# Sorting the experts of a mixture-of-experts stage on chip and giving each rank its own capacity

### Which function is being tuned?

```python
xn = layernorm(x)                          # x: 4 x 4096 x 1024, f32
def attn(xn):                              # 16 heads of 64
    Q, K, V = heads(xn @ Wq + bq), heads(xn @ Wk + bk), heads(xn @ Wv + bv)
    out = softmax(Q @ K.T / 8) @ V
    return layernorm(relu(out @ Wo + bo))
def ffn(xn):
    expert = argmax(xn @ Wr.T)             # 8 experts, one for each token
    inter = gelu(xn @ W1[expert] + b1[expert])       # 1024 -> 4096
    y = inter @ Wo2 + bo2 + xn             # one Wo2 for all experts
    return layernorm(y) * gamma + beta
out = x + attn(xn) + ffn(xn)
```

### What does the change do?

The experts are ranked by token count on VectorE, after the router's counts are known. The rank, not the expert, fixes the place: rank 0 has 296 slots, the following ones 288, 284, 272, 264, 260, 256 and 256, together 2176, or 17 blocks. The pieces of W1 and of b1 are gathered in the order of ranks by indirect DMAs, with index lists that are computed on chip; the 128 W1 loads thereby move from SyncE's queue to GpSimd's. A second run of the stage now takes place if a count exceeds the capacity of its rank. `res_scr` is first filled with x during attention, beta is added by accumulating DMAs in the fourth head pair, and the attention result by 16 accumulating DMAs from GpSimd's queue in place of 16 plain stores from SyncE's. The epilogue's GpSimd arithmetic is gone: VectorE forms x * rstd + bo2 in one operation and adds the mean term with the matmul result; xb has three buffers instead of two. The order of GpSimd's DMAs in the expert stage follows a table of modelled times.

```diff
 T = 2048
 NE = 8
 NP = 8
-CAP = 288
-NSLOT = NE * CAP
+CAPS = [296, 288, 284, 272, 264, 260, 256, 256]
+BASE = [sum(CAPS[:r]) for r in range(NE + 1)]
+NSLOT = BASE[NE]
 NBLK = NSLOT // 128
 NPASS = 8
-XR = 864
+XA = [(0, 296, 584)[r % 3] for r in range(NE)]
+XR = 868
...
+            return list(range(BASE[e - 1] // 128, BASE[e] // 128)) if e >= 1 else []
...
+            return list(range(-(-BASE[e + 1] // 128), -(-BASE[e + 2] // 128)))
...
+            return next(e for e in range(1, NE + 1) if BASE[e] >= 128 * (b + 1))
...
+        def pe_times():
+            at, now = {("T", b): 0.0 for b in range(3)}, 0.0
+            for e in range(NE):
+                outs = [(b, oc) for b in blocks_of_step(e) for oc in range(32)]
+                for ic in range(32):
+                    now += CAPS[e] / 300
+                    at["Z", e * 32 + ic] = now
+                    if ic % 8 == 4 and ic // 8 >= 1 and ic // 8 - 1 < len(loads_of_step(e)):
+                        now += 0.5
+                        at["T", loads_of_step(e)[ic // 8 - 1]] = now
+                    for b, oc in outs[ic * len(outs) // 32:(ic + 1) * len(outs) // 32]:
+                        now += 0.43
+                        if oc == 31:
+                            at["Y", b] = now
+            for b in blocks_of_step(NE):
+                now += 13.8
+                at["Y", b] = now
+            return at
+        def pool_order():
+            at = pe_times()
+            todo = [(at["Z", 2 * (k - 8) + 1], ("W", k)) for k in range(8, NE * 16)]
+            todo += [(at["T", b - 4] + 1.0, ("XE", b)) for b in range(4, NBLK)]
+            todo += [(at["Y", b - 3] + 7.0 if b >= 3 else at["Y", 0] - 12.0, ("X", b)) for b in range(2, NBLK)]
+            todo += [(at["Y", b] + 11.0, ("SC", b)) for b in range(NBLK)]
+            todo += [(at["Y", b] + 11.1, ("RES", b + 2)) for b in range(NBLK - 2)]
+            return [what for _, what in sorted(todo, key=lambda x: x[0])]
...
-            sy.wait_ge(s_dst, 1)
-            n = sy.value_load(npi[0:1, 0:1])
+            for t in range(16):
+                sy.wait_ge(s_P, 8 * t + 1)
+                sy.dma_start(out=res_scr[t * 128:(t + 1) * 128, :],
+                             in_=x_h[t * 128:(t + 1) * 128, :]).then_inc(s_rx, 16)
...
-            sy.wait_ge(s_O, 32)
-            sy.wait_ge(f_ix, 1)
-            for j in range(4):
-                sy.wait_ge(s_w1c[j], 16 * 32)
-            for k in range(4):
-                sy.dma_start(out=w1r[k][:, :], in_=w1bf[k]).then_inc(f_w[k], 16)
-            for tt in range(16):
-                sy.wait_ge(s_oa, tt + 1)
-                grp = 0 if tt < 5 else 1 if tt < 12 else 2
-                sy.dma_start(out=res_scr[tt * 128:(tt + 1) * 128, :], in_=rt[tt][:, :]).then_inc(s_rs[grp], 16)
-                if tt == 8:
-                    sy.wait_ge(s_rs[0], 16 * 5)
-                    for k in range(4, 8):
-                        sy.dma_start(out=w1r[k][:, :], in_=w1bf[k]).then_inc(f_w[k], 16)
-                    sy.dma_start(out=bo2s[:, :], in_=bo2_h[:, :]).then_inc(s_gb, 16)
+            sy.wait_ge(s_rs[0], 16 * 5)
+            sy.dma_start(out=bo2s[:, :], in_=bo2_h[:, :]).then_inc(s_gb, 16)
             sy.wait_ge(s_op, 16)
             sy.dma_start(out=gas[:, :], in_=ga_h[:, :]).then_inc(s_gb, 16)
-            sy.dma_start(out=bes[:, :], in_=be_h[:, :]).then_inc(s_gb, 16)
-            for k in range(8, NE * 16):
-                sy.wait_ge(f_Z, 2 * (k - 8) + 2)
-                sy.dma_start(out=w1r[k % 8][:, :], in_=w1bf[k]).then_inc(f_w[k % 8], 16)
...
-        def gp_gather_rows(ge, b):
+        def gp_gather_x(ge, b):
             if b >= 2:
-                ge.wait_ge(f_b2, b - 1)
-                ge.wait_ge(f_xa, b - 1)
+                ge.wait_ge(f_x, b - 1)
             ge.indirect_dma_start(
                 out=xg[b % 2][:, :], out_offset=None, in_=x_h[0:T, :],
                 in_offset=bass.IndirectOffsetOnAxis(idxg[:, b:b + 1], 0)).then_inc(f_xg[b % 2], 16)
+        def gp_gather_res(ge, b):
+            if b >= 2:
+                ge.wait_ge(f_o, b - 1)
             ge.indirect_dma_start(
                 out=rb[b % 2][:, :], out_offset=None, in_=res_scr[:, :],
                 in_offset=bass.IndirectOffsetOnAxis(idxg[:, b:b + 1], 0)).then_inc(f_rb[b % 2], 16)
-        def gp_beta(ge, b):
-            ge.wait_ge(f_rb[b % 2], 16 * (b // 2 + 1))
-            ge.wait_ge(f_xg[b % 2], 16 * (b // 2 + 1))
-            ge.tensor_tensor(out=rb[b % 2][:, :], in0=rb[b % 2][:, :], in1=xg[b % 2][:, :],
-                             op=ALU.add).then_inc(f_xa, 1)
-            ge.wait_ge(f_xa, b + 1)
-            ge.tensor_tensor(out=rb[b % 2][:, :], in0=rb[b % 2][:, :], in1=bes[:, :],
-                             op=ALU.add).then_inc(f_be, 1)
-        def gp_norm(ge, b):
-            ge.wait_ge(f_rs, b + 1)
-            if b >= 2:
-                ge.wait_ge(f_sc[b % 2], 16 * (b // 2))
-            ge.tensor_scalar(out=xb[b % 2][:, :], in0=xg[b % 2][:, :], scalar1=rsx[b % 2][:, :],
-                             scalar2=nmx[b % 2][:, :], op0=ALU.mult, op1=ALU.add).then_inc(f_nx, 1)
-            ge.wait_ge(f_nx, b + 1)
-            ge.tensor_tensor(out=xb[b % 2][:, :], in0=xb[b % 2][:, :], in1=bo2s[:, :],
-                             op=ALU.add).then_inc(f_b2, 1)
         def gp_scatter(ge, b):
             ge.wait_ge(f_o, b + 1)
             ge.indirect_dma_start(
                 out=y_h[:, :], out_offset=bass.IndirectOffsetOnAxis(idxs[:, b:b + 1], 0),
-                in_=xb[b % 2][:, :], in_offset=None,
-                bounds_check=T - 1, oob_is_err=False).then_inc(f_sc[b % 2], 16)
+                in_=xb[b % 3][:, :], in_offset=None,
+                bounds_check=T - 1, oob_is_err=False).then_inc(f_sc[b % 3], 16)
+        def gp_weights(ge, k):
+            if k >= 8:
+                ge.wait_ge(f_Z, 2 * (k - 8) + 2)
+            ge.indirect_dma_start(
+                out=w1r[k % 8][:, :], out_offset=None, in_=w1bf[:, :],
+                in_offset=bass.IndirectOffsetOnAxis(widx[:, k:k + 1], 0)).then_inc(f_w[k % 8], 16)
         def gp_ffn(ge, first):
-            nxt = 4
-            for b in range(NBLK):
-                while nxt < NBLK and in_order.index(("T", nxt - 4)) < in_order.index(("Y", b)):
-                    gp_gather_xe(ge, nxt)
-                    nxt += 1
-                    if nxt == 6:
-                        break
-                if b == 0:
-                    if first:
-                        ge.wait_ge(s_rs[0], 16 * 5)
-                        ge.wait_ge(s_rs[1], 16 * 7)
-                        ge.wait_ge(s_rs[2], 16 * 4)
-                        ge.wait_ge(s_gb, 48)
-                    for j in range(2):
-                        gp_gather_rows(ge, j)
-                    for j in range(2):
-                        gp_norm(ge, j)
-                        gp_beta(ge, j)
-                    while nxt < NBLK and in_order.index(("T", nxt - 4)) < in_order.index(("Y", b)):
-                        gp_gather_xe(ge, nxt)
-                        nxt += 1
-                gp_scatter(ge, b)
-                if b + 2 < NBLK:
-                    gp_gather_rows(ge, b + 2)
-                    gp_beta(ge, b + 2)
-                    gp_norm(ge, b + 2)
+            if first:
+                ge.wait_ge(s_rs[1], 16 * 7)
+                ge.wait_ge(s_rs[2], 16 * 4)
+                ge.wait_ge(s_gb, 32)
+            for j in range(2):
+                gp_gather_x(ge, j)
+            for j in range(2):
+                gp_gather_res(ge, j)
+            for what, i in pool_order():
+                if what == "W":
+                    gp_weights(ge, i)
+                elif what == "XE":
+                    gp_gather_xe(ge, i)
+                elif what == "X":
+                    gp_gather_x(ge, i)
+                elif what == "SC":
+                    gp_scatter(ge, i)
+                else:
+                    gp_gather_res(ge, i)
...
                     ge.wait_ge(s_P, 128 * g + 7 * c + 1)
+                    if g == 3 and c < 16:
+                        if c == 0:
+                            ge.wait_ge(s_rx, 16 * 16)
+                        ge.dma_start(out=res_scr[c * 128:(c + 1) * 128, :], in_=be_h[:, :],
+                                     max_dma_last_dim=4096, accum_op=ALU.add).then_inc(s_rbe, 16)
...
+            ge.wait_ge(s_ix, 1)
+            for r in range(NE):
+                ge.indirect_dma_start(
+                    out=b1s[:, r * 32:(r + 1) * 32], out_offset=None, in_=b1_h[:, :],
+                    in_offset=bass.IndirectOffsetOnAxis(bidx[:, r:r + 1], 0)).then_inc(s_b1, 16)
             ge.wait_ge(f_ix, 1)
             n = ge.value_load(npi[0:1, 0:1])
             for j in range(2):
                 ge.wait_ge(s_xns[j], 16 * 8)
+            ge.wait_ge(s_O, 32)
+            for j in range(4):
+                ge.wait_ge(s_w1c[j], 16 * 32)
+            for k in range(4):
+                gp_weights(ge, k)
```

(170 more changed lines are left out.)

90 lines of the change are left out of this document (43 added, 47 removed).

### What does the profiler show before the change?

The page is one execution under the profiler, slowest core; times in us unless marked ns, Lnnn a source line. Parts: engine busy times, 40 slices in busy tenths (PEclk is TensorE's granted clock), DMA queues, the critical chain, the costliest instruction groups (busy, mean ns, idle before and its releaser), DMA issues.

```text
span 1840.6 us, 43623 instructions; the slowest of 8 cores (1833.6 to 1840.6 us)
## 1 busy us (share of the span) xinstructions
PE 1667.7 (91%) x15711; PEld 948.7 (52%) x15784; DVE 845.8 (46%) x1554; ACT 1328.7 (72%) x1508; POOL 339.0 (18%) x357
## 2 busy tenths in 40 slices
PE   3779998999999999999999988889799999999992
PEld 3554554554554554554554543334666666666651
DVE  5752453443443444443443443148315455565454
ACT  3659998999999999999999999977533332333210
POOL 3211000000010000000000000001314344444342
PEclk9989999999999999999999999999999999999996
DMA  8735444445554454454444447637855655556411
GB/s 226 211 68 87 82 76 70 71 74 95 91 99 72 82 88 70 70 87 70 70 71 70 71 93 168 153 58 263 291 192 196 218 188 181 193 182 206 161 53 52
DMA packets 49314, 226.24 MB, mean 123 GB/s; under 512 B 7632, under 2 KB 8272, under 8 KB 46800
## 3 DMA queue, kind: packets, MB, share of 16 engines
q0 software_dynamic: 20160, 120.08, 33.8%
q1 hardware_dynamic: 28368, 102.84, 17.3%
q10 hardware_dynamic: 576, 0.45, 0.1%
HBM read 286.25 MB, written 97.52 MB: 209 GB/s over the span
## 4 chain that ended last, share of the span: by engine, by line
PE 83%; issue 6%; DVE 4%; ACT 4%; DMA 2%; DVEq 0%; SPq 0%; POOL 0%; ACTq 0%; POOLq 0%
PE accAB L954 23%; PE sc L943 14%; PE zp L734 14%; PE yp L747 11%; PE fb L836 8%; PE fb L841 5%; PE yp L1040 3%; ACT P L1180 3%; PE fb L851 1%; DMA xt<-xseq 1%; PE fb L794 1%; PE fb L801 1%; PE tp L901 1%; ACT xnf L1145 1%; DMA xg<-xseq,idxg 1%
## 5 line engine op out<-in xcount | busy, mean ns | idle before, releaser
L1180 ACT ACTIVATE P<-sc,tiny 128x1024 bf16<-128x1024 f32 x1024 | 1059.5, 1124 | 29.6 <-PE sc L943 25.7
L954 PE MATMUL accAB<-P,V 64*128 64x512 bf16 x4096 | 626.2, 377 | 10.1 <-DVE stAB L1478 4.7
L943 PE MATMUL sc<-QT,KT 64*128 64x512 bf16 x2048 | 403.9, 378 | 53.9 <-issue 24.4
L734 PE MATMUL zp<-xeT,w1r 128*128 128x288 bf16 x2048 | 289.6, 287 | 9.7 <-ACT hT L1087 9.7
L1087 ACT ACTIVATE hT<-zp,small 128x288 bf16<-128x288 f32 (+2 forms) x256 | 120.1, 470 | 239.1 <-PE zp L734 235.2
L954 PEld LDWEIGHTS accAB<-P,V 64*128 64x128 bf16 x4096 | 224.8, 93 | 113.3 <-issue 38.0
L943 PEld LDWEIGHTS sc<-QT,KT 64*128 64x128 bf16 x2048 | 123.5, 93 | 278.5 <-issue 250.4
L747 PE MATMUL yp<-wo,hT 128*128 128x512 bf16 x1032 | 263.2, 379 | 2.9
L734 PEld LDWEIGHTS zp<-xeT,w1r 128*128 128x128 bf16 x2048 | 200.7, 98 | 103.3 <-issue 10.3
L661 POOL DMA_DIRECT2D w1bf<-w_c x128 | 63.1, 493 | 885.7 <-ACT P L1180 885.7
L836 PE MATMUL fb<-xnT,wqkv 64*128 64x512 bf16 x1344 | 214.5, 377 | 3.3 <-DVE QT L1319 0.6
(11 more groups left out here) (152 smaller groups left out, 1297.9 us busy)
## 6 DMA issues: line engine op xcount, KB each, us to landing
w1bf<-w_c POOLq DMA_DIRECT2D x128, 512.0 KB, 5.5
w1r<-w1bf SPq DMA_DIRECT2D x128, 512.0 KB, 4.5
xt<-xseq SPq DMA_DIRECT2D x32, 512.0 KB, 8.2
wo2bf<-wo_c POOLq DMA_DIRECT2D x16, 512.0 KB, 5.8
wo<-wo2bf SPq DMA_DIRECT2D x16, 512.0 KB, 5.3
res_scr<-rt SPq DMA_DIRECT2D x16, 512.0 KB, 3.3
xn_scr<-xnf POOLq DMA_DIRECT2D x16, 256.0 KB, 8.4
wqkv<-wq_c POOLq DMA_DIRECT2D x8, 256.0 KB, 7.7
```

What stands on the lines that cost most here:

```text
L734: ins = te.matmul(zp[z % 2][:, 0:CAP], w1r[k % 8][:, kc * 256 + (ic % 2) * 128:kc * 256 + (ic % 2 + 1) * 128], xeT[:, kc * XR + lo:kc * XR ...
L943: ins = te.matmul(sc[n % 2][:, h * 512:(h + 1) * 512], KT[g % 2][h * 64:(h + 1) * 64, c * 128:(c + 1) * 128], QT[g % 2][h * 64:(h + 1) * 6 ...
L954: return te.matmul(acc[h][:, :], V[(n // 128) % 2][lo:lo + 64, c * 192 + h * 64:c * 192 + h * 64 + 128], P[n % 6][lo:lo + 64, h * 512:(h + ...
L1180: se.activation(out=P[n % 6][:, :], in_=sc[n % 2][:, :], func=AF.Exp, bias=negm[g % 2][:, :], scale=0.125).then_inc(s_P, 1)
```

### How long did it take before?

| | before |
|---|---|
| time, median of 3 runs | 1847.58 us |
| lowest and highest | 1846.56 and 1861.35 us |
| profiled execution, slowest core | span 1840.6 us |
| spans of the 8 cores | 1833.6 to 1840.6 us |
| granted TensorE clock | 0.980 to 0.985 |
| busy: TensorE, ScalarE, VectorE, GpSimd | 91%, 72%, 46%, 18% |
| chain that ended last | TensorE 83%, issue 6%, VectorE 4%, ScalarE 4%, DMA 2% |
| HBM | 286.25 MB read, 97.52 MB written, 209 GB/s |

### Did it help?

Change in run time: +1.9%.

The kernel became slower: 1889.71 us, median of 4 runs, beside 1854.46 us, median of 4 runs, for the kernel before, a ratio of 1.0192 with a 95% interval of 1.0118 to 1.0265. The forecast was 1817 us, range 1798 to 1845. One of the four runs took 2029.92 us, with a granted clock of 0.83 to 0.85 on the cores of one die, and is left out of the ratio.

The account below looks back on a forecast made before the run. The prediction took TensorE to set the pace in the expert stage, but VectorE the end. From 1847.6 us it took 28 for fewer slots and 11 at the end, added 8 for hand-over and ranks: 1817 us, range 1798 to 1845.

Parts of the forecast that it names:

- The sum of the narrower expert stage: Expert stage, paced by TensorE: 2176 slots instead of 2304 save 13.9 us of W1 and 13.8 us of output matmuls, -28 us.
- The end: After the last matmuls: VectorE, which lagged TensorE by 13 us, should keep up; 11 us of that taken as gain.
- The step that failed: Residual's accumulating DMAs: charged only at the hand-over, 6 us; no charge for those adding beta or x copies during attention.
- The hand-over term: Attention to expert stage: accumulating stores at twice a plain store's cost make tile 11 a little late, W1 queues; +6 us.
- The 2 us for the ranks and for the W1 gathers: About 40 small VectorE operations and W1 gathers on GpSimd's queue: +2 us, as eight W1 buffers cover some 30 us.
- The strongest counter-case: Hand-over: accumulations at a third of store rate, GELU waits 30 us, TensorE starves 20; about 1862 us; slower by over 1%: 0.12.
- second run of the expert stage: Expert stage: a core whose sorted counts exceed a rank's capacity runs a second pass, over 500 us more; called far rarer.

### Why was the prediction wrong?

The main cause of the slower kernel is that accumulating DMAs filled the DMA engines during attention, where the prediction had charged nothing for them. Sixteen of them add beta to the scratch rows in the fourth head pair. From 600 to 720 us the share of time in which the DMA engines of core 1 are busy is 1.00 there instead of about 0.43, TensorE's own instruction packets come late, and the head pair takes 166.3 us instead of 135.6 in the median of the cores. With these sixteen DMAs alone left out it takes 135.7 us and the kernel 1859.9 us instead of 1889.7, which is 1.0088 of the kernel before instead of 1.0192.

- **The sum of the narrower expert stage was right.** 28 us were predicted for 2176 slots instead of 2304, from 0.1225 us for a W1 matmul of 288 columns and 0.215 us for one of 512. With no accumulating DMA in the kernel the stage fell from 518.0 to 489.9 us on cores 4 to 7, where nothing else disturbed it: 28.1 us. In the kernel as changed only 7 us of it were left.
- **The end was right in kind and a little small.** VectorE was to keep up with TensorE, worth 11 us; the end after the last matmul went from 35.6 to 19.2 us, 16.4 us.
- **The step that failed: accumulating DMAs were priced for the hand-over only.** The prediction asked what they cost where the first GELU waits for them. It put at nothing, without a reason, what the sixteen others and the sixteen copies of x cost in attention, where no engine waits for their data. They cost 31 and about 10 us. They do it through a resource that the chain of waits doesn't name: TensorE's instructions come by the same DMA engines. In the fourth head pair TensorE has 50 gaps of over 1 us on 8 cores, and before there was none. All 50 end 0.8 to 1.8 us after one of its 16,384-byte instruction packets lands, and those of one core lie 256 instructions or a multiple of that apart, to within 2. In the first head pair, where the copies of x run, there are 20 such gaps, and none once the copies are left out. The same sixteen accumulations at half the rate, over two head pairs at a DMA share of 0.70 to 0.80, cost 5 us instead of 31, so it is saturation and not a fixed price for each. As plain copies they cost 10 us, so two thirds of the price is the accumulation. That the late packets cause the gaps follows from these places and times, without exception; the fetches were not delayed or moved by themselves in any run. The gaps add up to 21 of the 31 us on a core; the rest falls in windows where the granted clock was 0.84 to 0.96 instead of 1.00, and was not taken apart.
- **The hand-over term was too small.** 6 us were charged at twice the price of a plain store. A 4096-byte packet of these stores takes 328 ns instead of 159, which is twice, but a store then lands after 13.1 us in the median instead of 3.3. GELU's first wait grew from 8.5 to 14.4 us. GpSimd waits for the same stores, 11 to 19 us, before it gathers rows and the next W1 tiles, and a second stall of 6 to 14 us followed: on cores 0 and 4 to 7 TensorE waited 6.0 to 11.4 us for a W1 tile. With these stores plain and all else as changed, the expert stage was 17 us shorter on cores 4 to 7 and 7 us on cores 0 to 3, though the kernel as a whole stayed at 1.0195 of the kernel before, because the fourth head pair was longer still in that run (169.8 us).
- **The 2 us for the ranks and for the W1 gathers were too small.** The ranking operations were taken as short and hidden. An operation takes some 0.17 us, but as the next one waits for it, they start 0.28 us apart, and the chain stands in front of the drain that TensorE waits for: 21.4 us instead of 11.9, and with the accumulations and x copies gone the first head pair is still 9 us longer. Loading W1 from SyncE's queue again, on top of a kernel without accumulation, took it from 1835.2 to 1821.0 us, by 12 us of the expert stage on cores 0 to 3. Late W1 tiles don't explain all of it: on core 1 of the changed kernel ScalarE stood still from 1386.8 to 1397.3 us in the first expert, with nothing that the profile shows to wait for, while GpSimd issued thirteen indirect DMAs in a row from 1380.3 us on. Why is open.
- **The strongest counter-case had the right part and the wrong place.** It named slow accumulations with a stall of 30 us at the hand-over and 1862 us. The measured excess there was 6 us of first wait and 6 to 14 us of later stalls, and the time was 1889.7 us by what happened in attention. No core needed a second run of the expert stage.

Added up for the mean of the cores, whose parts can be summed: +4 us before the first drain, +19 in the first head pair (VectorE's chain 9, x copies about 10), +30.5 in the fourth, +3 in the last, +1 up to the first W1 matmul, then -7 in the expert stage and -17 at the end, with -0.6 elsewhere: together +33 us. The time of the kernel is that of its slowest core, and those are on die 0, where the mean is +42 us, because the last head pair (+6) and the expert stage (513.8 us against 506.8) were the worse ones there.

What the Trainium skill says of two of these points bears on them. "Collectives: The Full Stack", section "The bandwidth ceiling: the fold count and why AG ≠ RS ≠ AR", puts the price of an add in the DMA path down to its two source reads. This case's traces agree for adds from SBUF (328 ns a packet, 159 plain) and for adds from DRAM at the half rate (328 ns), and show more for the latter once the DMA engines are full (538 ns; 248 for plain copies in their place, medians of all cores' packets). "Runtime: NRT & Kernel Launch", section "Instruction fetch mechanics", says that each sequencer fetches its instructions by a DMA queue of its own in 16 KiB blocks of 256 instructions, and that this is mostly hidden. The packets of 16,384 bytes and the gaps 256 instructions apart agree; that it stays hidden does not hold here once the DMA engines are full.

### What carries over to other kernels?

Before moving work from an engine to DMAs, add up the DMA engines' time in the stretch that receives it, with an accumulating packet at two to three times a plain one: near a share of 1.0 TensorE loses time even where it waits for none of that data, because its instructions come by the same way, and the waits show it only as "issue". Background transfers of this kind should be spread. No safe share was measured: 0.45 cost nothing, 0.70 to 0.80 held evenly over two head pairs cost 5 us, and the x copies cost about 10 us in the first head pair at a mean share of 0.70 to 0.86, so a mean over a long stretch hides short full ones. And a chain of tiny dependent operations is priced by its length, with the engine that waits behind it, not by its busy time.

### What did the runs show of the hardware that was not expected?

- TensorE idles when the DMA engines are full, without any semaphore: 21 us on a core in a window of 200 us (on core 1 a mean DMA share of 0.90, and 1.0 from 600 to 720 us), 2.6 us in 340 us at about 0.7, and none at 0.44. In the windows with such gaps the granted clock of core 1 fell to 0.96, 0.94 and 0.84 over 40 us each.
- One 4096-byte packet took 159 ns as a plain store or load and 328 ns as an accumulation, from SBUF or, at the half rate, from DRAM. In the crowded fourth head pair it took 538 ns as an accumulation from DRAM and 248 ns as a plain copy from DRAM to DRAM, medians of all cores' packets.
- While GpSimd issued rows of indirect DMAs back to back, TensorE and ScalarE stalled in the last head pair on cores 0 to 3 and not on cores 4 to 7, in every run of a kernel with the change, while the two dies are alike in the kernel before. Without accumulation the cores of die 0 ended 28 us after those of die 1 (1830.7 and 1802.9 us). The cause stays open.
